# Recommender tower on one core: ScalarE's copies reordered, one pick moved between fills, front-with-gathered products taken by tile

## Chip, core and metric

One core of one Trainium2 chip runs the kernel. The metric is the device time of one execution in microseconds. The engines are TensorE (PE, its weight loads PEld), VectorE (DVE), ScalarE (ACT), GpSimd (POOL) and SyncE (SP); the last issues most of the DMAs. The kernel writes out each engine's program by hand and orders the engines among themselves with semaphores.

## What is computed

512 samples look up one row of 64 values in each of 39 tables. Only the sum of each row is used: 39 sums a sample, whose 741 pairwise products, with 16 dense values, go through three layers of weights.

```python
e = jnp.stack([tbl_0[ids[:, 0]], ..., tbl_38[ids[:, 38]]], axis=1)
s = jnp.sum(e, axis=-1)
z = s[:, _ROW] * s[:, _COL]          # all pairs of 39 fields
h = jnp.concatenate([z, dense_ctx], axis=1)
h = jnp.maximum(h @ W_top1 + b_top1, 0.0)   # 757 -> 512
h = jnp.maximum(h @ W_top2 + b_top2, 0.0)   # 512 -> 256
y = h @ W_top3                              # 256 -> 1
```

## The kernel before

The batch is cut into four tiles of 128 samples; a sample is a partition of the array z, which has 768 columns (16 dense, 741 products, padding) a tile. z is transposed in six chunks of 128 columns by TensorE and copied to z_t, since layer 1 contracts over these columns. Tiles 0 and 1 (EARLY) have one order of columns, tiles 2 and 3 (LATE) another; the first chunk is the same in both.

The 29 small tables (at most 1280 rows) are never gathered. They come whole into the core, the row sums of each group of four fields are made by VectorE (sum_rows, split_mid, split_low), and TensorE picks the row of each sample by a product with a one-hot matrix. For group g (0 to 7) the steps are: spread_rows (TensorE) and make_onehot (ScalarE); spread_cols (TensorE) and make_mask (ScalarE); pick (TensorE, needs the one-hots and the split sums of the group, and the masking of the group before); mask_picked (VectorE); add_up (TensorE); copy_sums (ScalarE), which puts the sums of the group's fields into s. The "fourth group" is g = 3; the front is groups 0 to 3, 16 fields.

The 10 big tables are gathered by 40 indirect DMAs, ten a tile, in the order of tiles, which GpSimd issues one behind the other. In tile 0 and tile 2 VectorE sums the ten rows of 64, in tile 1 ScalarE does (sum_big in its program: one activation with an accumulator for each field), in steps of 5, 2, 2 and 1 fields (STEPS), each step waiting for its own gathers. The last step signals big_summed[1]. In tile 3 VectorE works step by step.

Products: cross, within, diagonals and outer on VectorE write blocks of z. outer(EARLY, early["big", "front"], ...) makes the 160 products of the ten gathered fields with the 16 front fields, for tiles 0 and 1 at once (320 elements in a partition). It needs the gathered sums of both tiles, and chunk 1 of the two early tiles is complete with it; its signal makes early_rows 2.

TensorE's turn(k, ...) transposes chunks into one of two banks, each waited for by copy_turned or copy_tile (ScalarE), which signals z_copied. Turn 0 is chunk 0 of all four tiles and needs early_rows 1; turn 1 is chunk 1 of tiles 0 and 1 and needs early_rows 2 and all eight masks; turn 3 and turn 4 follow with late_rows 1 and early_rows 4. layer1_front is the layer-1 product of chunk 0 for all samples, in four output blocks n of 128; it needs z_copied 1 and the weights of chunk 0. fill(n) issues n products of a constant 128 x 128 matrix into a bank that nobody reads; they keep TensorE running.

Every engine takes its instructions in the written order, and a wait stops all that stands behind it on that engine. ScalarE's order around the change is: masks 5 and 6, the first five gathered sums of tile 1, mask 7, the copy of turn 0, the other five gathered sums, the copy of the sums of group 4, the copy of turn 1. VectorE's is: reduction of half of group 5, masking of group 4, reduction of its other half, split_mid(5), wait for the gathered sums of tiles 0 and 1, the outer product, then the low split of group 5 and further products. TensorE's is: masks' spreads and fills, turn 0, three fills, layer1_front block 0, pick(4), block 1, add_up(4), blocks 2 and 3, turn 1, pick(5).

Of the kernel before, what the change touches and what calls it, by code (L numbers as in the profile page):

```python
# [27 lines left out]
FRONT = 4  # L28
# [4 lines left out]
def plan(rows):  # L33

    big = [f for f in range(FIELDS) if rows[f] > SMALL_ROWS]
    small = sorted((f for f in range(FIELDS) if rows[f] <= SMALL_ROWS), key=lambda f: (-(-rows[f] // P), f))
    cols = [-(-rows[f] // P) for f in small]
    groups = [(f0, min(GROUP, len(small) - f0)) for f0 in range(0, len(small), GROUP)]
    assert len(groups) == 8 and groups[-1][1] == 1
    return small, big, cols, groups  # L40
# [44 lines left out]
def build(nc, rows, idx_big, ids_rep, tables, big_tables, dense, w1, w2, cuts, vectors, tail_rows, signs_c, ident_c, out):  # L85
# [5 lines left out]
    small, big, cols, groups = plan(rows)  # L91
    NS, NBIG, NG = len(small), len(big), len(groups)
# [12 lines left out]
    with ExitStack() as ctx:  # L105
# [3 lines left out]
        def sem(name):  # L109
            return ctx.enter_context(nc.semaphore(name))  # L110
# [53 lines left out]
        big_summed = [sem(f"big_summed{t}") for t in range(TILES - 1)]  # L164
        step_summed = sem("step_summed")
        dense_copied, early_rows, late_rows = sem("dense_copied"), sem("early_rows"), sem("late_rows")
# [7 lines left out]
        def halves(g):  # L174

            return sum(-(-n // 2) for _, n in groups[:g])
# [85 lines left out]
        def _(act):  # L262
# [11 lines left out]
            def make_mask(g):  # L274
                q = groups[g][1] * QUAD
                if g == 0:
                    act.wait_ge(vec_in, 16)
                act.wait_ge(col_spread, g + 1)
                nc.scalar.activation(col_mask[0:q, g, :], MASK[0:q, :], ACT.Relu,  # L279
                                     bias=vec[0:q, V_M:V_M + 1]).then_inc(mask_made, 1)  # L280

            def copy_sums(g):
                f0, n = groups[g]
                act.wait_ge(summed, g + 1)
                nc.scalar.copy(s[:, :, f0:f0 + n], sums[:, :, 0:n]).then_inc(s_copied, 1)  # L285
# [5 lines left out]
            def sum_big(t, k0, k1):  # L291
                for k in range(k0, k1):
                    a, b = STEPS[k]
                    act.wait_ge(gathered[t][k], 16 * (b - a))
                    for f in range(a, b):
                        i = nc.scalar.activation(rows_b[:, t, f, :], rows_b[:, t, f, :], ACT.Copy,  # L296
                                                 accum_out=s[:, t, NS + f:NS + f + 1])
                if k1 == len(STEPS):
                    i.then_inc(big_summed[t], 1)

            def copy_turned(k, out_z, width):
                act.wait_ge(turned, k + 1)
                nc.scalar.copy(out_z, TURN[k % 2][:, 0:width]).then_inc(z_copied, 1)  # L303
# [35 lines left out]
            make_mask(5)  # L339
            copy_sums(3)  # L340
            make_mask(6)
            sum_big(1, 0, 1)
            make_mask(7)
            copy_turned(0, z_t[:, 0, :], B)
            sum_big(1, 1, 4)
            copy_sums(4)
            copy_turned(1, z_t[:, 1, 0:2 * P], 2 * P)
            copy_turned(2, z_t[:, 2, 0:2 * P], 2 * P)
            copy_sums(5)
# [20 lines left out]
        def _(dve):  # L370
# [29 lines left out]
            def sum_rows(g, h):  # L400
                if g == 0 and h == 0:
                    dve.wait_ge(parts_zeroed, 1)
                dve.wait_ge(table_in[g][h], 16)
                for f, n, c in runs(fields_of(g, h)):
                    src = table[:, col0[f] * D:col0[f + n] * D].rearrange("p (f c d) -> p f c d", c=c, d=D)
                    nc.vector.tensor_reduce(parts[:, f:f + n, 0:c], src, AX.X, ALU.add).then_inc(rows_summed, 1)  # L406

            def upper(g, k):

                f0, n = groups[g]  # L410
                part = parts[:, f0:f0 + n, k * CMAX:(k + 1) * CMAX]
                return part, part.bitcast(bf16).rearrange("p f (c two) -> p f c two", two=2)[:, :, :, 1]

            def split_mid(g):
                whole, lead = upper(g, 0)
                dve.wait_ge(rows_summed, reduces[g])
                nc.vector.tensor_tensor(upper(g, 1)[0], whole, lead, ALU.subtract).then_inc(rest_made, 1)

            def split_low(g):
                whole, lead = upper(g, 1)  # L420
                dve.wait_ge(rest_made, g + 1)
                nc.vector.tensor_tensor(upper(g, 2)[0], whole, lead, ALU.subtract).then_inc(parts_made, 1)
# [10 lines left out]
            ALL, EARLY, LATE = slice(0, TILES), slice(0, 2), slice(2, TILES)  # L433

            def block_of(t, a, n, m):

                width = t.stop - t.start
                return z[:, t, a:a + n * m].rearrange("p t (j i) -> p t j i", j=n), [P, width, n, m]

            def outer(t, a, j0, n, i0, m):  # L440

                rows_z, shape = block_of(t, a, n, m)
                return nc.vector.tensor_tensor(rows_z, s[:, t, j0:j0 + n].unsqueeze(3).broadcast_to(shape),  # L443
                                               s[:, t, i0:i0 + m].unsqueeze(2).broadcast_to(shape), ALU.mult)
# [90 lines left out]
            within(ALL, early, 0, FRONT).then_inc(early_rows, 1)  # L535
            sum_rows(4, 1)
            split_mid(4)
            split_low(4)
            sum_rows(5, 0)
            mask_picked(4)  # L540
            sum_rows(5, 1)
            split_mid(5)
            dve.wait_ge(big_summed[0], 1)
            dve.wait_ge(big_summed[1], 1)
            outer(EARLY, early["big", "front"], NS, NBIG, 0, groups[FRONT][0]).then_inc(early_rows, 1)
            split_low(5)
            outer(EARLY, early["mid"], NS + FIVE, NBIG - FIVE, NS, FIVE)
            diagonals(EARLY, early, ("fives",), NS, FIVE, 2)
# [42 lines left out]
        def _(pe):  # L591
# [13 lines left out]
            def spread_cols(g):  # L605
                m, q, a = groups[g][1] * QUAD, g // 2 * QUAD, HIGH0 + g % 2 * P
                if g == 0:
                    pe.wait_ge(bits_made, 2)
                else:
                    pe.wait_ge(mask_made, g)  # L610
                nc.tensor.matmul(MASK[0:m, :], signs[q:q + QUAD, a:a + m], bits[q:q + QUAD, 2, :],  # L611
                                 start=True, stop=True).then_inc(col_spread, 1)

            def fill(n, into=SPARE):

                for _ in range(n):
                    nc.tensor.matmul(into[:, :], filler[:, :], filler[:, :].unsqueeze(1).broadcast_to([P, B // P, P]),  # L617
                                     start=True, stop=True)

            def pick(g):  # L620
                f0, n = groups[g]
                pe.wait_ge(onehot_made, halves(g + 1))
                pe.wait_ge(parts_made, g + 1)
                if g >= 1:
                    pe.wait_ge(masked_made, g)
                for j in range(n):
                    lead = parts[:, f0 + j, :].bitcast(bf16).rearrange("p (q two) -> p q two", two=2)[:, :, 1]
                    i = nc.tensor.matmul(PICK[j * QUAD:(j + 1) * QUAD, :], lead, onehot[:, f0 + j, :],  # L628
                                         start=True, stop=True)
                i.then_inc(picked, 1)  # L630

            def add_up(g):
                q, n = groups[g][1] * QUAD, groups[g][1]
                pe.wait_ge(masked_made, g + 1)
                if g >= 1:
                    pe.wait_ge(s_copied, g)
                for t in range(TILES):
                    i = nc.tensor.matmul(sums[:, t, 0:n], masked[0:q, g % 2, t * P:(t + 1) * P],  # L638
                                         signs[0:q, ADD0:ADD0 + n], start=True, stop=True)
                i.then_inc(summed, 1)  # L640
# [14 lines left out]
            def layer1(n, c, is_late, a, b, last=False):  # L655
                w = nc.tensor.matmul(low[n][:, a:b], w1_s[:, slot(c, is_late), n * P:(n + 1) * P], z_t[:, c, a:b],  # L656
                                     start=c == 0, stop=last, skip_group_check=True)
                if last:
                    w.then_inc(l1_done, 1)
# [3 lines left out]
            def layer1_front(n0, n1):  # L663
                pe.wait_ge(onehot_made, halves(NG))
                pe.wait_ge(w1_in[0], 16)
                pe.wait_ge(z_copied, 1)
                for n in range(n0, n1):
                    layer1(n, 0, False, 0, B)
# [91 lines left out]
            fill(2)  # L760
            spread_cols(4)
            add_up(2)
            fill(4)
            pick(3)
            spread_cols(5)
            fill(4)
            add_up(3)
# [10 lines left out]
            layer1_front(1, 2)  # L778
            add_up(4)
            layer1_front(2, NB1)  # L780
            pe.wait_ge(early_rows, 2)
            turn(1, [(0, 1), (1, 1)])
            pick(5)
# [132 lines left out]
```

## Time and profile before

| | |
|---|---|
| median of 3 runs | 68.93 us (68.85 to 69.03) |
| profiled execution | 69.45 us, span 67.5 us |
| TensorE busy | 61.5 us (91%), 330 instructions |
| VectorE busy | 42.1 us (62%), 119 instructions |
| ScalarE busy | 32.2 us (48%), 76 instructions |
| GpSimd busy | 39.5 us (59%), 46 instructions |
| layer-1 products (L656) | 24.0 us, 112 matmuls |
| fills (L617) | 19.4 us, 63 matmuls |
| HBM read | 14.55 MB, mean 216 GB/s |
| granted clock of TensorE, mean | 0.999 |

The profile is of one execution. Times in it count from the start of the span; the 1.95 us by which the execution is longer than its span lie outside it. "Idle before" is how long an engine stood still ahead of an instruction, and what released it. Matmuls overlap each other and the weight loads, so a TensorE record runs on behind the start of the next one. TensorE's busy share includes the fills, which compute nothing that is used.

### The profile page before, as it was taken

What the parts mean: (1) busy time and instruction counts of PE and PEld (TensorE: products, weight loads), DVE (VectorE), ACT (ScalarE), POOL (GpSimd) and SP (SyncE); (2) the same over time, 40 slices, a digit from 0 to 9 for tenths busy, and PEclk for the clock granted to TensorE, in tenths of its full rate; (3) what the DMA queues carried; (4) which work ended last, traced back from release to release, by engine and by line L of the source; (5) the groups of instructions that cost most, each with busy time, mean ns of one, the idle gap of its engine ahead of it and who ended that gap; (6) DMA issues with size and microseconds to landing.
All of it is one profiled execution on the core that took longest, in us unless ns stands there. A gap on an engine that the chain in (4) does not pass through costs nothing. (4 is left out here: it accounts for less than half of the span.)

```text
span 67.5 us, 1038 instructions
## 1 busy us (share of the span) xinstructions
PE 61.5 (91%) x330; PEld 34.2 (51%) x330; DVE 42.1 (62%) x119; ACT 32.2 (48%) x76; POOL 39.5 (59%) x46
## 2 busy tenths in 40 slices
PE   3998799999999999919998989999999999999960
PEld 1322122322233233504327846678888998996930
DVE  1002598899999469990999999838963054321320
ACT  0703999989999765495211212113255642010600
POOL 6078778678688688687687788687688600000000
PEclk9999999999999999999999999999999999999999
DMA  0989999999999999999999992111101010000000
GB/s 0 210 279 349 363 391 420 387 376 389 374 395 398 380 374 385 393 377 374 358 384 375 361 298 60 19 33 35 19 19 39 19 19 0 0 0 0 0 0 1
DMA packets 6762, 14.60 MB, mean 216 GB/s; under 512 B 1891, under 2 KB 2534, under 8 KB 6758
## 3 DMA queue, kind: packets, MB, share of 16 engines
q1 hardware_dynamic: 5046, 13.21, 53.6%
q0 software_dynamic: 1280, 1.31, 7.1%
q10 hardware_dynamic: 432, 0.03, 0.4%
q8 instruction: 2, 0.03, 0.2%
q14 instruction: 2, 0.02, 0.1%
HBM read 14.55 MB, written 0.00 MB: 216 GB/s over the span
## 5 line engine op out<-in xcount | busy, mean ns | idle before, releaser
L257 POOL DMA_INDIRECT rows_b<-in_big_table,idx x40 | 38.4, 959 | 13.6 <-issue 11.9
L656 PE MATMUL bank<-z_t,w_s 128*128 128x256 f32 (+2 forms) x112 | 24.0, 357 | 1.7 <-ACT z_t L303 1.7
L406 DVE TENSOR_REDUCE parts<-table 128x20 f32<-128x1280 f32 (+2 forms) x15 | 20.2, 1347 | 2.6 <-DMA table<-in_small_tables 2.5
L617 PE MATMUL bank<-filler 128*128 128x512 bf16 x63 | 19.4, 421 | 1.1 <-DVE filler L371 1.1
L656 PEld LDWEIGHTS bank<-z_t,w_s 128*128 128x128 f32 x112 | 16.9, 190 | 4.7 <-issue 3.6
L271 ACT ACTIVATE onehot<-bank 128x1024 bf16<-128x1024 f32 (+1 forms) x15 | 14.0, 1015 | 2.8 <-PE bank L601 2.8
L617 PEld LDWEIGHTS bank<-filler 128*128 128x128 bf16 x63 | 5.0, 104 | 8.8 <-issue 6.2
L303 ACT COPY z_t<-bank 128x256 f32<-128x256 f32 (+1 forms) x8 | 3.2, 395 | 9.6 <-PE bank L652 9.6
L710 PE MATMUL bank<-w_s,h 128*128 128x256 f32 x32 | 7.6, 381 | 0.0
L430 DVE TENSOR_TENSOR masked<-bank,col_mask 128x512 bf16<-128x512 f32 (+1 forms) x8 | 5.5, 686 | 3.2 <-PE bank L628 1.6
L443 DVE TENSOR_TENSOR z<-s 128x128 f32<-128x128 f32 (+11 forms) x23 | 6.0, 273 | 1.8 <-ACT s L285 1.6
L312 ACT ACTIVATE h<-bank,vec 128x128 f32<-128x128 f32 (+1 forms) x12 | 4.4, 402 | 4.9 <-PE bank L656 4.9
L279 ACT ACTIVATE col_mask<-bank,vec 128x512 bf16<-128x512 f32 (+1 forms) x8 | 5.6, 702 | 1.4 <-PE bank L611 1.3
L710 PEld LDWEIGHTS bank<-w_s,h 128*128 128x128 f32 x32 | 5.8, 190 | 0.6
L601 PE MATMUL bank<-bits,signs 32*128 32x512 bf16 x29 | 5.2, 399 | 0.5 <-ACT onehot L271 0.4
L652 PE MATMUL bank<-ident,z 128*128 128x128 f32 x24 | 4.6, 282 | 0.3 <-DVE z L443 0.3
L601 PEld LDWEIGHTS bank<-bits,signs 32*128 32x128 bf16 x29 | 1.3, 92 | 6.4 <-ACT onehot L271 3.8
L499 DVE TENSOR_TENSOR h<-bank,tail 128x256 f32<-128x256 f32 x3 | 1.3, 425 | 4.7 <-PE bank L710 4.7
L652 PEld LDWEIGHTS bank<-ident,z 128*128 128x128 f32 x24 | 3.0, 141 | 2.4 <-DVE z L443 1.3
L296 ACT ACTIVATE rows_b<-rows_b 128x64 f32<-128x64 f32 x10 | 2.4, 246 | 3.2 <-DMA rows_b<-in_big_table,idx 3.2
L307 ACT COPY z_t<-bank 128x384 f32<-128x384 f32 (+2 forms) x3 | 1.1, 372 | 5.5 <-PE bank L652 5.5
L474 DVE TENSOR_REDUCE s<-rows_b 128x2 f32<-128x128 f32 (+2 forms) x4 | 1.3, 315 | 3.8 <-DMA rows_b<-in_big_table,idx 3.8
(34 smaller groups left out, 30.9 us busy)
## 6 DMA issues: line engine op xcount, KB each, us to landing
table<-in_small_tables SPq DMA_DIRECT2D x9, 640.0 KB, 13.0
w_s<-in_w SPq DMA_DIRECT2D x11, 256.0 KB, 14.3
table<-in_small_tables SPq DMA_DIRECT2D x5, 512.0 KB, 7.5
rows_b<-in_big_table,idx POOLq DMA_INDIRECT x40, 5.5
w_s<-in_w SPq DMA_DIRECT2D x1, 512.0 KB
ids_s<-in_ids_rep SPq DMA_DIRECT2D x3, 128.0 KB, 6.7
table<-in_small_tables SPq DMA_DIRECT2D x1, 320.0 KB, 16.8
tail<-in_tail_rows SPq DMA_DIRECT2D x1, 256.0 KB, 12.3
```

The source lines that it names most:

```text
L257: nc.gpsimd.indirect_dma_start(rows_b[:, t, f, :], None, big_tables[f], bass.IndirectOffsetOnAxis(ap=idx[:, i:i + 1], axis=0)).then_inc(ga ...
L271: nc.scalar.activation(onehot[:, f0 + 2 * h:f0 + 2 * h + m, :], bank[h][:, 0:m, :], ACT.Relu).then_inc(onehot_made, 1)
L279: nc.scalar.activation(col_mask[0:q, g, :], MASK[0:q, :], ACT.Relu, bias=vec[0:q, V_M:V_M + 1]).then_inc(mask_made, 1)
L312: nc.scalar.activation(h1[:, n, a:b], low[n][:, a:b], ACT.Relu, bias=vec[:, V_B1 + n:V_B1 + n + 1]).then_inc(h1_made, 1)
L406: nc.vector.tensor_reduce(parts[:, f:f + n, 0:c], src, AX.X, ALU.add).then_inc(rows_summed, 1)
L430: nc.vector.tensor_tensor(masked[0:q, g % 2, :], PICK[0:q, :], col_mask[0:q, g, :], ALU.mult).then_inc(masked_made, 1)
L443: return nc.vector.tensor_tensor(rows_z, s[:, t, j0:j0 + n].unsqueeze(3).broadcast_to(shape), s[:, t, i0:i0 + m].unsqueeze(2).broadcast_to ...
L601: i = nc.tensor.matmul(low[j], signs[q:q + QUAD, k * P:(k + 1) * P], bits[q:q + QUAD, g // SLOTS, :], start=True, stop=True)
L617: nc.tensor.matmul(into[:, :], filler[:, :], filler[:, :].unsqueeze(1).broadcast_to([P, B // P, P]), start=True, stop=True)
L652: i = nc.tensor.transpose(TURN[k % 2][:, x * P:(x + 1) * P], z[:, t, c * P:(c + 1) * P], ident[:, :])
L656: w = nc.tensor.matmul(low[n][:, a:b], w1_s[:, slot(c, is_late), n * P:(n + 1) * P], z_t[:, c, a:b], start=c == 0, stop=last, skip_group_c ...
L710: w = nc.tensor.matmul(L2_BANKS[t][:, 0:N2], h1[:, n, t * P:(t + 1) * P], w2_s[:, n, :], start=n == 0 and t < TILES - 1, stop=n == NB1 - 1)
```

## The change

ScalarE makes the last mask and copies turn 0 before any of tile 1's gathered sums. Seven of these (steps 0 and 1) follow, then the copy of the sums of group 4, then the last three (steps 2 and 3). VectorE's product of front and gathered fields is taken in two instructions of 160 elements: tile 0's between split_mid(4) and split_low(4), behind big_summed[0], tile 1's in the old place, behind big_summed[1]; the second signals. TensorE's four fills between add_up(2) and pick(3) become two ahead of pick(3) and two behind it, and two new fills stand ahead of the wait for early_rows 2 and turn 1.

```diff
@@ -339,11 +339,11 @@
             make_mask(5)
             copy_sums(3)
             make_mask(6)
-            sum_big(1, 0, 1)
             make_mask(7)
             copy_turned(0, z_t[:, 0, :], B)
-            sum_big(1, 1, 4)
+            sum_big(1, 0, 2)
             copy_sums(4)
+            sum_big(1, 2, 4)
             copy_turned(1, z_t[:, 1, 0:2 * P], 2 * P)
@@ -535,14 +535,15 @@
             sum_rows(4, 1)
             split_mid(4)
+            dve.wait_ge(big_summed[0], 1)
+            outer(slice(0, 1), early["big", "front"], NS, NBIG, 0, groups[FRONT][0])
             split_low(4)
             sum_rows(5, 0)
             mask_picked(4)
             sum_rows(5, 1)
             split_mid(5)
-            dve.wait_ge(big_summed[0], 1)
             dve.wait_ge(big_summed[1], 1)
-            outer(EARLY, early["big", "front"], NS, NBIG, 0, groups[FRONT][0]).then_inc(early_rows, 1)
+            outer(slice(1, 2), early["big", "front"], NS, NBIG, 0, groups[FRONT][0]).then_inc(early_rows, 1)
             split_low(5)
@@ -760,8 +761,9 @@
             spread_cols(4)
             add_up(2)
-            fill(4)
+            fill(2)
             pick(3)
+            fill(2)
             spread_cols(5)
@@ -778,6 +780,7 @@
             add_up(4)
             layer1_front(2, NB1)
+            fill(2)
             pe.wait_ge(early_rows, 2)
             turn(1, [(0, 1), (1, 1)])
             pick(5)
```

## Rows read from the trace of the kernel before

**Rows 1.** Chain of waits in order of time: start us, us, what
```profile
40.32 0.16 DVE z L443
...
40.52 0.44 PE bank L652 x2
...
65.25 0.42 DVE h_w L504
```

**Rows 2.** Stretches: length, each engine's busy us (instructions), clock, DMA share, GB/s
```profile
27.00:30.40 3.40, 1.96 (x12) 1.01 (x11) 3.32 (x6) 2.49 (x14) 2.51 (x3) 1.00 1.01 383
...
34.70:40.50 5.80, 5.29 (x31) 3.73 (x30) 5.78 (x24) 1.16 (x4) 4.51 (x5) 1.00 1.00 350
```

**Rows 3.** Timeline, VectorE: start us, us, instruction [idle before <-releaser]
```profile
24.25 0.69 DVE L430 TENSOR_TENSOR masked<-bank,col_mask 128x512 bf16<-128x512 f32 x1 [1.59 <-PE bank L628]
...
31.93 0.69 DVE L430 TENSOR_TENSOR masked<-bank,col_mask 128x512 bf16<-128x512 f32 x1 [1.54 <-issue]
32.53 1.48 DVE L406 TENSOR_REDUCE parts<-table 128x20 f32<-128x1280 f32 x1
...
34.17 0.48 DVE L443 TENSOR_TENSOR z<-s 128x320 f32<-128x320 f32 x1
...
39.18 0.31 DVE L443 TENSOR_TENSOR z<-s 128x160 f32<-128x160 f32 x1
```

**Rows 4.** Timeline, TensorE's matmuls, from the last spread to the front product
```profile
26.72 0.38 PE L611 MATMUL bank<-bits,signs 32*32 32x512 bf16 x1
...
27.70 0.60 PE L652 MATMUL bank<-ident,z 128*128 128x128 f32 x4
28.14 0.81 PE L617 MATMUL bank<-filler 128*128 128x512 bf16 x3
30.39 1.10 PE L656 MATMUL bank<-z_t,w_s 128*128 128x512 f32 x2 [1.45 <-ACT z_t L303]
31.42 0.40 PE L628 MATMUL bank<-onehot,parts 128*32 128x512 bf16 x4
...
32.81 1.96 PE L656 MATMUL bank<-z_t,w_s 128*128 128x512 f32 x4
```

**Rows 5.** Timeline, TensorE's weight loads, last front product and turn 1
```profile
33.76 0.19 PEld L656 LDWEIGHTS bank<-z_t,w_s 128*128 128x128 f32 x1 [0.24 <-issue]
34.70 0.20 PEld L652 LDWEIGHTS bank<-ident,z 128*128 128x128 f32 x2 [0.75 <-DVE z L443]
```

**Rows 6.** Timeline, ScalarE, from the first gathered sum to the last
```profile
27.91 0.26 ACT L296 ACTIVATE rows_b<-rows_b 128x64 f32<-128x64 f32 x1 [1.36 <-DMA rows_b<-in_big_table,idx]
...
29.12 0.66 ACT L279 ACTIVATE col_mask<-bank,vec 32x512 bf16<-32x512 f32 x1
29.69 0.56 ACT L303 COPY z_t<-bank 128x512 f32<-128x512 f32 x1
...
33.16 0.26 ACT L296 ACTIVATE rows_b<-rows_b 128x64 f32<-128x64 f32 x1 [1.05 <-DMA rows_b<-in_big_table,idx]
33.33 0.19 ACT L296 ACTIVATION_READ_ACCUMULATOR rows_b<-rows_b 128x1 f32 x1
```

**Rows 7.** Gathers: all forty, then tile 1's fifth (21.0) and tenth (27.3)
```profile
DMA to landing us min/median/max: 2.4/5.5/6.8
...
L257 POOL DMA_INDIRECT rows_b<-in_big_table,idx x1: 944/944/944, 21.0 to 21.0; - x1
...
DMA to landing us min/median/max: 6.8/6.8/6.8
...
L257 POOL DMA_INDIRECT rows_b<-in_big_table,idx x1: 947/947/947, 27.3 to 27.3; - x1
...
DMA to landing us min/median/max: 5.9/5.9/5.9
```

**Rows 8.** Load of layer 1's weights for chunk 0: issue, and time to landing
```profile
L213 SPq DMA_DIRECT2D w_s<-in_w x1: 433/433/433, 11.8 to 11.8; - x1
...
DMA to landing us min/median/max: 15.8/15.8/15.8
```

## The prediction

> **What bounds the kernel now.** I read the chain of waits first. From 40.52 us to the last product on VectorE at 65.25 it is TensorE work without a gap; at 40.52 TensorE was released by VectorE, whose own products end just before [rows 1]. So everything that lets TensorE reach "turn 4" (the transposes at 40.52) earlier should reach the end. I then followed the engines backward from there. VectorE is the carrier between 34.17 and 40.5: the stretches show it busy 5.78 of 5.80 us from 34.70 on [rows 2]. It starts that stretch with the pair products of the front fields with the ten gathered fields, at 34.17, 0.48 us long [rows 3], and "turn 1" follows at 34.70, the weight load of which sat 0.75 us idle for VectorE [rows 5]. The question is what sets 34.17.
>
> Backward again. VectorE stood idle 1.54 us ahead of the masking at 31.93, which needs the picks of group 4; after it come the reduction at 32.53 and a short split, and the outer product at 34.17, so 1.64 us from 32.53 to 34.17 with nothing to wait for [rows 3]. The picks start at 31.42, right behind the first layer-1 product at 30.39, and that product waited 1.45 us for z_t, ScalarE's copy of "turn 0" [rows 4]. The transposes had run at 27.70, 0.60 us long [rows 4]. ScalarE copied them only at 29.69, because its order has the first five gathered sums, then the last mask, ahead of the copy; the sums waited 1.36 us for a gather and ran from 27.91 to 29.12, so 0.24 us for one of the five [rows 6]. So a gather that landed at 21.0 + 6.8 = 27.8 us [rows 7] holds up, through ScalarE's order, a copy that needs none of it. That is the wait that ends last.
>
> **Part 1, ScalarE's order.** The last mask needs only a spread, at 26.72 for 0.38 us [rows 4], so it can run at 27.1 to 27.8 (0.66 us long [rows 6]). The copy then finds turn 0 finished at 28.30 and the 0.05 us that such a copy starts behind its transposes; it takes 28.33 to 28.89 (0.56 us, [rows 6]). The layer-1 product started 0.70 us after the copy's start (30.39 against 29.69) [rows 4, 6]; now 29.03, **1.36 us earlier**. Its other needs are there: the three fills behind turn 0 end at 28.95 in the records [rows 4], and the weights of chunk 0 landed at 11.8 + 15.8 = 27.6 [rows 8]. Seven sums follow at 0.24 us, from 28.89 to about 30.6. The cost of delaying the first five is nil, as nobody reads any until the tenth is ready.
>
> The copy of the sums of group 4 now stands ahead of the last three sums. The picks move from 31.42 to 30.06; masking starts 0.51 us later as before (31.42 to 31.93) at 30.57 [rows 3, 4]. VectorE's idle time of 1.54 us shrinks to about 0.2 to 0.4, since its reduction of the fifth group, unhindered before, ends near 30.2 to 30.4. Adding up starts when the masking (0.69 us) ends, near 31.3, and lies within the gap of TensorE's products; the sums can be copied by 31.9, with the tenth gather still out. If the adding up were to come late, ScalarE would hold back three sums behind this wait; it has 33.2 - 31.9 = 1.3 us to spare.
>
> **The new limit.** The tenth gather of the second tile lands at 27.3 + 5.9 = 33.2 [rows 7]; ScalarE began the tenth sum at 33.16 after 1.05 us of waiting [rows 6]. With the read of the accumulator it ended at 33.52, where the earlier copies make no difference. Before, this was hidden, for VectorE came to its wait at 34.17. Now VectorE masks at 30.57, reduces from 31.17 and would be ready at 31.17 + 1.64 = 32.8. So it waits for the gather: start at 33.55.
>
> **Part 2, the product split by tile.** Tile 0's half (its gathered sums were ready long ago) is done in VectorE's earlier slack; only tile 1's is left behind the last gather. The nearest row of its size, 160 elements, is 0.31 us (39.18) against 0.48 us for both [rows 3]. The split costs 0.14 us in all, in time where VectorE would be idle, and takes 0.17 us off the critical step. It puts tile 0's half ahead of the low split of group 4, which the picks need: that split ends near 28.9 or, should VectorE not gain from part 3, 29.3, both ahead of 30.06. Turn 1 starts at 33.55 + 0.31 + 0.05 (the distance from 34.65 to 34.70 [rows 3, 5]) = **33.91**, against 34.70: 0.79 us earlier.
>
> **Part 3, fills and picks.** Picking group 3 two fills earlier lets the masking of it start earlier. The waiting there is 1.59 us on VectorE [rows 3]; a fill is about 0.21 us (three in 0.81 less the tail that overlaps [rows 4]), so VectorE gains 0.43 us, up to its next wait on the copied sums. Nothing on the path needs this, since turn 0 is held by TensorE's own stream. The number of fills there is unchanged; one more change between fill and other work costs TensorE 0 to 0.1 us, which would start the front at 29.13; the gather hides it. The two new fills ahead of turn 1 are extra: 0.43 us, at most 0.53. The distance from the first layer-1 product to the third is 32.81 - 30.39 = 2.42 us, and the last two pass in four records of 0.43 us, one weight load of 0.19 us and the 0.24 us ahead of it [rows 5], so in 1.71 us (1.96 in the records, with the tail) [rows 4]. With 29.03 TensorE is through at 33.16, with the fills at 33.6 to 33.7. Turn 1 is at 33.91, so **0.2 to 0.3 us of cover** is left. If that cover were gone, up to 0.53 us of fills would be on the path.
>
> **Behind turn 1.** From turn 1 to turn 4, VectorE, TensorE and ScalarE answer only to one another, so all moves by 0.79. Transfers that don't move: weights and tables of later stages, none of which is the last thing waited for behind 34.7 (from 34.70 to 40.50 VectorE is idle for 0.02 us of 5.80 in all [rows 2]), and the gathers of the last tile, which the chain of waits doesn't touch from 40.52 on [rows 1]. I carry all of 0.79 through, and D below has the case that it is given back.
>
> **A rule against it.** ScalarE's row gives 0.24 us from one sum to the next. The Trainium skill, "ScalarE: Activation LUTs", Rules for kernel authors, budgets about 0.3 us per ACTIVATE and 0.83 ns per element, an estimate of 0.35 us for these 64 elements. By it the last sum and its read would leave ScalarE later and turn 1 would be 0.2 to 0.3 us later; the trace has the real duration and doesn't agree, so the sum goes without it.
>
> **The sum.** Profiled execution: 69.45 us, span 67.50; predicted span 66.7 and 68.66 in all. The median of the timed runs, 68.93, is 0.52 below the profiled one, and I subtract from it: 68.93 - 0.79 = **68.14**.
>
> **Rivals.**
> *A, the gathers set both ends.* The old path hangs on the fifth gather of tile 1, the new one on the tenth. The fifth took 6.8 us, the longest of all forty, where the median is 5.5; the tenth took 5.9 [rows 7]. Where the fifth is quicker in the timed runs, the kernel before is already quicker there (and its median is 0.52 us under the profiled time), while the tenth may land as it does here. A gain of 0.79 - 0.52 = 0.27 is left: 68.66. With the tenth also 0.3 late nothing is left: 68.9. For it speaks the odd 6.8 us; against it that the timed runs lie within 0.18 us, and a profiled run may be slower for other reasons. The Trainium skill, "DMA: Bandwidth & Descriptors", Queues, rings and completion order, says that the DMA engines take turns between queues packet by packet; by that the landing depends on what the other queue holds. The trace agrees so far: 2.4 us at the least, and 5.9 and 6.8 us in the stretch where the DMA engines are busy all the time (share 1.01) [rows 2, 7].
> *B, TensorE as the bound.* If the tenth gather lands 0.3 us or more earlier, turn 1 starts when the fills are through, at 33.6 and no earlier: gain 1.1, 67.83. For it speaks the median of 5.5 us, under the tenth's 5.9 [rows 7]; against it, that the path needs a quicker tenth gather alone.
> *C, slower: the fills exposed.* Turn 1 can't start before the first layer-1 product plus 2.42 + 1.71 + 0.53 = 4.66 us. If that product doesn't move (30.39), this is 35.05 against 34.70: 0.35 slower, 69.28. It decides from a start later than 30.04, that is where less than 0.35 of the 1.36 us is won. Against it: I found no second wait under the copy, and the rows of turn 0 end 1.4 us before its copy.
> *D, no effect.* Turn 1 comes early, but a wait of VectorE for something that doesn't move, a table or a later gather, takes the gain back before turn 4 or turn 8: within 0.2 of 68.93. Against it: from 34.70 VectorE hardly waits at all [rows 2].
> The granted clock is no rival: it is 1.00, the 2.4 GHz level, in the stretch that holds nearly the whole 1.45 us gap and in the one from 34.70 [rows 2], and the change makes that gap shorter.
>
> **How the numbers follow.** Forecast, 68.14, own range 67.95 to 68.35: 0.58. A: 0.22, over two thirds of it still faster by more than 0.3% (0.21 us, about what a measurement of this kernel can tell from no change). B: 0.10. C: 0.05. D: 0.05. Faster 0.58 + 0.10 + 0.16 = 0.84; same 0.06 + 0.05 = 0.11; slower 0.05. The range runs from B's 67.8 to 68.7, which takes in A's 68.66.
>
> **What would show it.** In the changed kernel: the copy of turn 0 near 28.3 and the first layer-1 product near 29.0; VectorE's wait ahead of masking group 4 down to some 0.3 us; a new wait of VectorE, about 0.7 us, ahead of tile 1's product, released by ScalarE's last gathered sum at 33.5; turn 1 at 33.9; turn 4 at 39.7; from there the same row of TensorE pieces. Turn 1 started by fills rather than by VectorE would be B or C. If turn 1 is early and turn 4 is not, D. It is wrong if the copy starts late, or if the fifth gather lands before 27.4.

## The result and the profile after

Over 20 runs each, the changed kernel takes 68.64 us (68.09 to 69.59) and the kernel before 68.94 us (68.69 to 71.75): ratio 0.9949, 95% interval 0.9925 to 0.9972. It is faster, by 0.5%, where 1.1% was forecast. The three runs behind the 68.93 of the prediction are the first three of these 20 of before, so the median has hardly moved with the other 17. Times here and below are medians over all executions; the ratios, and the medians of spans, leave out executions that took over 1.5% longer than the fastest of the same kernel.

The profiled execution of the changed kernel takes 68.46 us with a span of 66.4 us, where 68.66 and 66.7 were forecast. Against the profile of before (69.45 and 67.5) that is 1.0 us; against the timed runs of before it is 0.5. So the profile of before is what has to be explained.

Chain of waits of the changed kernel (start us, us, what), to set beside [rows 1]:

```profile
39.20 0.16 DVE z L443
...
39.41 0.44 PE bank L653 x2
...
64.13 0.42 DVE h_w L504
```

From turn 4 on nothing has changed but the start: 24.72 us from 39.41 to VectorE's last product, against 24.73 from 40.52. The gain of 1.1 us in this pair of profiles lies wholly ahead of turn 4.

Timeline of TensorE's matmuls in the changed kernel (start us, us, instruction, idle before), the lines that answer to [rows 4]:

```profile
27.02 0.60 PE L653 MATMUL bank<-ident,z 128*128 128x128 f32 x4
27.45 0.81 PE L618 MATMUL bank<-filler 128*128 128x512 bf16 x3
28.38 1.10 PE L657 MATMUL bank<-z_t,w_s 128*128 128x512 f32 x2
29.41 0.40 PE L629 MATMUL bank<-onehot,parts 128*32 128x512 bf16 x4
...
30.80 1.96 PE L657 MATMUL bank<-z_t,w_s 128*128 128x512 f32 x4
32.60 0.59 PE L618 MATMUL bank<-filler 128*128 128x512 bf16 x2
33.59 0.44 PE L653 MATMUL bank<-ident,z 128*128 128x128 f32 x2 [0.39 <-DVE z L443]
```

The first layer-1 product has lost its wait of 1.45 us. Turn 0 itself is at 27.02, 0.68 us earlier than in [rows 4], although nothing ahead of it was made shorter: the two executions differ by that much (in the second profile of the changed kernel it is at 27.67).

ScalarE in the changed kernel, to set beside [rows 6]:

```profile
26.46 0.68 ACT L279 ACTIVATE col_mask<-bank,vec 32x512 bf16<-32x512 f32 x1 [0.60 <-PE bank L612]
27.65 0.58 ACT L303 COPY z_t<-bank 128x512 f32<-128x512 f32 x1 [0.51 <-PE bank L653]
...
30.98 0.17 ACT L285 COPY s<-bank 128x16 f32<-128x16 f32 x1 [1.07 <-PE bank L639]
31.47 0.26 ACT L296 ACTIVATE rows_b<-rows_b 128x64 f32<-128x64 f32 x1 [0.32 <-DMA rows_b<-in_big_table,idx]
...
32.82 0.26 ACT L296 ACTIVATE rows_b<-rows_b 128x64 f32<-128x64 f32 x1 [0.77 <-DMA rows_b<-in_big_table,idx]
32.99 0.19 ACT L296 ACTIVATION_READ_ACCUMULATOR rows_b<-rows_b 128x1 f32 x1
```

And VectorE, to set beside [rows 3]:

```profile
23.03 0.69 DVE L430 TENSOR_TENSOR masked<-bank,col_mask 128x512 bf16<-128x512 f32 x1 [1.13 <-PE bank L629]
...
29.92 0.69 DVE L430 TENSOR_TENSOR masked<-bank,col_mask 128x512 bf16<-128x512 f32 x1 [0.65 <-issue]
30.53 1.47 DVE L406 TENSOR_REDUCE parts<-table 128x20 f32<-128x1280 f32 x1
...
33.21 0.33 DVE L443 TENSOR_TENSOR z<-s 128x160 f32<-128x160 f32 x1 [0.97 <-ACT rows_b L296]
```

Here stands the forecast new limit: VectorE waits 0.97 us for ScalarE's last gathered sum, which in this execution waits for the tenth gather. The gathers, fifth and tenth of tile 1, to set beside [rows 7]:

```profile
L257 POOL DMA_INDIRECT rows_b<-in_big_table,idx x1: 940/940/940, 21.0 to 21.0; - x1
DMA to landing us min/median/max: 6.0/6.0/6.0
...
L257 POOL DMA_INDIRECT rows_b<-in_big_table,idx x1: 944/944/944, 27.3 to 27.3; - x1
DMA to landing us min/median/max: 5.5/5.5/5.5
```

### The profile page after: what moved, and what is told of

Read it like the earlier page. It is cut to its first block and busy times, and to the rows that moved or that the text cites. A ratio compares the mean times of both kernels' runs of the same rounds, so it can differ in the third digit from the quotient of the medians.

```text
span 66.4 us, 1042 instructions
## 1 busy us (share of the span) xinstructions
PE 61.6 (93%) x332; PEld 34.3 (52%) x332; DVE 42.5 (64%) x120; ACT 32.4 (49%) x76; POOL 39.6 (60%) x46
## 5 line engine op out<-in xcount | busy, mean ns | idle before, releaser
L443 DVE TENSOR_TENSOR z<-s 128x160 f32<-128x160 f32 (+10 forms) x24 | 6.2, 267 | 2.8 <-ACT s L285 1.6
L629 PE MATMUL bank<-onehot,parts 128*32 128x512 bf16 x29 | 3.2, 391 | 0.0
```

## The experiments

Theory 1: in the kernel before, the way to turn 1 already hangs on the gathers. How much ScalarE's order costs depends on the landing of the fifth gather, and the first profile had an unusually late one. Theory 2: the span gains the full 1.1 us every time, and time outside the span takes part of it back. Theory 3: the new fills cost time on the path. "Span" below, where it isn't said to be that of a profile, is the median of the spans of a kernel's timed runs; for the kernel before it was 66.8 to 66.85 in all four sets of comparison runs. The changed kernel itself ran again in the first of these sets only, so its 66.4 to 66.5 is compared across sets elsewhere.

**The kernel before again, twice, and the changed kernel again.** No edit.

> The kernel before, unchanged, to see its spread. Theory 1 (the gathers set both ends, and the first profile of before had a late fifth gather, 6.8 us): a new profile has it at about 6.0 us, its span is 66.8 to 67.1 in place of 67.5, and the spans of the timed runs lie there too. Theory 2 (the span gains the full 1.1 us in every run, and time outside the span takes it back in the changed kernel): spans again 67.4 to 67.6, time outside the span 1.5 us against 2.1 us in the changed kernel.

> The kernel before, a third profile. Theory 1: the fifth gather of tile 1 takes 5.4 to 6.2 us, not 6.8, the first layer-1 product starts at 28.8 to 29.5, VectorE waits for ScalarE's last gathered sum ahead of the 320-element product, span 66.5 to 67.0. Rival (the first profile was the typical one and the second the exception): 6.6 to 7.0 us, product unhindered at 34.1, span 67.5.

> The changed kernel, unchanged, on the same chip. Both theories: ratio 0.995, span 66.4 to 66.6. Theory 1: its span is about 0.4 us under that of the kernel before here. Theory 2: 1.0 us under it, with the time outside the span 0.6 us larger.

The kernel before: ratios to itself 0.9965 (0.9916 to 1.0013) and 0.9967 (0.9927 to 1.0006), spans 66.7 and 66.8. The changed kernel again: 68.45 us, 0.9907 (0.9866 to 0.9947), span 66.4, so 0.45 us under that of the kernel before in the same set. In the second profile of the kernel before, the fifth gather, TensorE, and VectorE read as follows, one view a fence:

```profile
L257 POOL DMA_INDIRECT rows_b<-in_big_table,idx x1: 940/940/940, 21.0 to 21.0; - x1
DMA to landing us min/median/max: 5.4/5.4/5.4
```

```profile
28.84 1.10 PE L656 MATMUL bank<-z_t,w_s 128*128 128x512 f32 x2 [0.94 <-ACT z_t L303]
...
33.70 0.44 PE L652 MATMUL bank<-ident,z 128*128 128x128 f32 x2 [0.47 <-DVE z L443]
```

```profile
33.15 0.49 DVE L443 TENSOR_TENSOR z<-s 128x320 f32<-128x320 f32 x1 [0.46 <-ACT rows_b L296]
```

This is the reading that decides. The fifth gather came even earlier than the 6.0 us that was expected (profile's span 66.5, where 66.8 to 67.1 was). In the unchanged kernel VectorE waits for the *tenth* gather too, and turn 1 starts at 33.70, where the second profile of the changed kernel has 33.70 as well. There it was the ninth gather that came last: issued at 26.1, it took 6.3 us, and the sum of the tenth, which had taken 5.5 from 27.4, followed without a wait. ScalarE in that profile:

```profile
32.46 0.26 ACT L296 ACTIVATE rows_b<-rows_b 128x64 f32<-128x64 f32 x1 [0.65 <-DMA rows_b<-in_big_table,idx]
...
32.95 0.24 ACT L296 ACTIVATE rows_b<-rows_b 128x64 f32<-128x64 f32 x1
```

So "the tenth gather" below stands for the last gathers of tile 1, whichever of them lands last.

In the third profile of before the fifth gather took 6.2 us:

```profile
L257 POOL DMA_INDIRECT rows_b<-in_big_table,idx x1: 944/944/944, 21.0 to 21.0; - x1
DMA to landing us min/median/max: 6.2/6.2/6.2
```

```profile
29.67 1.10 PE L656 MATMUL bank<-z_t,w_s 128*128 128x512 f32 x2 [1.24 <-ACT z_t L303]
...
33.98 0.44 PE L652 MATMUL bank<-ident,z 128*128 128x128 f32 x2
```

Set in order, the kernel before has:

| fifth gather, us to landing | first layer-1 product | turn 1 | span |
|---|---|---|---|
| 6.8 [rows 7] | 30.39 | 34.70 | 67.5 |
| 6.2 | 29.67 | 33.98 | 66.8 |
| 5.4 | 28.84 | 33.70 (tenth gather) | 66.5 |

With the first two the product follows the gather, and turn 1 follows the product by 4.31 us; in the third the tenth gather has taken over. In four profiles of kernels with the new order whose fifth gather is issued at the same time (20.9 to 21.1) it took 6.0 us (the changed kernel, shown above), 6.4, 6.1 and 6.2. The 6.8 is the longest of the seven. Theory 2 falls with this: the spans of the kernel before lie mostly at 66.6 to 67.0, and the 67.5 of the first profile is at their upper end (of 28 in the first set, one is longer). The changed kernel's spans are 66.2 to 66.6 there, a narrower spread, as fits a path on which the fifth gather no longer lies. For none of the timed executions is the landing of the gather on record; that the spread of the spans comes from it is read from the three profiles.

**ScalarE's order alone.**

```diff
-            sum_big(1, 0, 1)
             make_mask(7)
             copy_turned(0, z_t[:, 0, :], B)
-            sum_big(1, 1, 4)
+            sum_big(1, 0, 2)
             copy_sums(4)
+            sum_big(1, 2, 4)
```

> ScalarE's new order alone, without the split of the product, the moved pick and the new fills. Theory 1 (what the order can give is capped by the tenth gather): the 320-element product starts behind the last gathered sum like the split one, so turn 1 is 0.17 us later than in the changed kernel, and the time is 0.15 to 0.2 us above it, ratio 0.997 to the kernel before. Theory 3 (the new fills cost something on the path): as fast as the changed kernel or faster, ratio 0.995 or less.

68.76 us, 0.9935 (0.9898 to 0.9973), span 66.6, thus 0.2 above the changed kernel in the same set. In its profile the product waits 1.04 us for the sums and starts at 33.58 in its long form (the profiled execution is one of the longer ones, with a span of 66.9):

```profile
33.58 0.49 DVE L443 TENSOR_TENSOR z<-s 128x320 f32<-128x320 f32 x1 [1.04 <-ACT rows_b L296]
```

The first layer-1 product is at 28.68 without a wait: the first part does what it was said to do, and the tenth gather caps what it brings.

**The changed kernel without the two new fills.**

```diff
             layer1_front(2, NB1)
-            fill(2)
```

> The changed kernel without the two new fills ahead of turn 1. Theory 1 (turn 1 waits for the tenth gather through VectorE, and the fills are covered): same time as the changed kernel, turn 1 idle 0.8 to 0.9 us in place of 0.39. Theory 3 (the fills are exposed in the timed runs): 0.2 to 0.5 us faster than the changed kernel. Should the granted clock need them, it would be below 1.0 somewhere behind 33 us, and the time 1 us or more above.

68.34 us, 0.9908 (0.9867 to 0.9949), span 66.5: the same as the changed kernel. TensorE's own stream had its first layer-1 product at 29.04 here, as in the second profile of the changed kernel, so these two are compared. The idle time of the weight load ahead of turn 1 is larger and its place isn't (by the matmuls it is 0.31 us, where 0.8 to 0.9 was expected from the first profile, whose stream was 0.66 us earlier). The weight-load view has, without the fills:

```profile
33.73 0.20 PEld L653 LDWEIGHTS bank<-ident,z 128*128 128x128 f32 x2 [1.13 <-DVE z L443]
```

and with them, in the second profile of the changed kernel:

```profile
33.70 0.20 PEld L653 LDWEIGHTS bank<-ident,z 128*128 128x128 f32 x2 [0.34 <-DVE z L443]
```

Theory 3 falls. The granted clock was 1.0 in all its executions.

**One more gather ahead of tile 1's.** Both kernels get this edit, the additional gather writing a tile that nobody reads (its allocation, and a wait for it ahead of the last output, aren't shown). All gathers of tiles 1 to 3 are issued one step later:

```diff
             for t in range(TILES):
+                if t == 1:
+                    nc.gpsimd.indirect_dma_start(rows_x[:, :], None, big_tables[0], ...idx[:, 0:1]...).then_inc(extra_in, 16)
                 for k, (a, b) in enumerate(STEPS):
```

> The changed kernel with the same additional gather. Theory 1 (only the tenth gather sets turn 1): 1.1 to 1.3 us slower than the changed kernel, span near 67.7. Rival (TensorE, with its new fills, sets turn 1 in the timed runs): less by its slack, 0.7 to 1.0 us.

> The kernel before with one more gather (same rows as the first, into a tile nobody reads) ahead of tile 1's ten, so that GpSimd issues these one step of 1.25 us later. Theory 1 (the way to turn 1 hangs on tile 1's gathers in the kernel before too): 1.1 to 1.3 us slower than before, span near 68.1. Rival (in the timed runs of before TensorE's and VectorE's own work sets turn 1, with some slack under it): 0.5 to 0.9 us slower.

The changed kernel: 69.66 us, span 67.65, 1.2 us above 66.45. One step of 1.25 us of GpSimd passes to the end whole, as the theory says; VectorE's wait grows from 0.97 to 1.71 us, turn 1 stands at 34.75 and turn 4 at 40.56, 5.81 us behind it as before, so the later gathers of tiles 2 and 3 add nothing up to there.

```profile
34.37 0.33 DVE L450 TENSOR_TENSOR z<-s 128x160 f32<-128x160 f32 x1 [1.71 <-ACT rows_b L303]
```

The kernel before lost much more: 72.00 us, 1.0279 (1.018 to 1.0377), a ratio that rests on its two quickest executions. In one of six the granted clock was 1.0, with a span of 67.9, 1.1 above 66.8; in the other five its mean was 0.975 and the span 68.9 to 70.7. Its profile is of one of the five and is read in the last section. So the slope of 1.1 rests on one execution here.

**Two gathers fewer ahead of tile 1's.** Fields 5 and 6 of tile 0 are not gathered and take the sums of fields 0 and 1 (the sums' part of the edit isn't shown), so tile 0's results are other ones:

```diff
                 for k, (a, b) in enumerate(STEPS):
+                    if t == 0 and k == 1:
+                        continue
```

> The kernel before with two of tile 0's gathers left out (fields 5 and 6 of the ten take the sums of fields 0 and 1, so tile 0's products of these two are of other rows), so that tile 1's gathers are issued 2.5 us earlier. Theory 1: ScalarE and VectorE no longer wait for gathers of tile 1, turn 1 comes 1.0 to 1.3 us earlier, span near 65.6. Rival (own work sets it): under 0.4 us gained.

> The changed kernel with the same two gathers left out, with the same effect on tile 0's products. Theory 1: no wait for a gather is left, and TensorE sets turn 1 through the two new fills (rival B of the prediction): turn 1 at the first layer-1 product + 4.6 us, 0.4 to 0.6 us earlier than in the changed kernel, span near 66.0; it is then slower than the kernel before with the same gathers left out. Rival (the order of ScalarE gains by itself): as fast as that one or faster.

The kernel before: 68.44 us, 0.9894 (0.9851 to 0.9937), span 66.3, a gain of 0.5 us, half of the 1.0 to 1.3 expected. TensorE reached turn 0 late enough that the first layer-1 product was at 28.93, without a wait, and turn 1 followed it by the same 4.31 us as above (VectorE's product at 32.70, load of turn 1 at 33.24). One of its twelve executions took 98.17 us at a granted clock of 0.576; no other run did so, and nothing on record says why. The changed kernel: 68.36 us, 0.9877 (0.9814 to 0.9939), span 66.5, nothing gained over 66.45, where 0.4 to 0.6 was expected. Against the kernel before with the same edit its span is 0.2 us longer, as Theory 1 said, its time is not. With the gathers out of the way, the two fills are what stands before turn 1:

```profile
28.97 1.10 PE L666 MATMUL bank<-z_t,w_s 128*128 128x512 f32 x2
...
33.19 0.59 PE L627 MATMUL bank<-filler 128*128 128x512 bf16 x2
33.62 0.38 PE L662 MATMUL bank<-ident,z 128*128 128x128 f32 x2
```

No wait is noted ahead of turn 1. In the two profiles the first layer-1 product starts within 0.04 us of each other, and VectorE's masking of group 5 is at 34.86 with the fills and 34.54 without: 0.3 us for the fills, once they have no cover. That is rivals B and C of the prediction, reached on purpose.

The size of both gains was overrated for two reasons. The early part of TensorE's stream, which moved by 1.0 us between profiles (turn 0 at 26.66 to 27.70), was left out. And what is gained at turn 1 doesn't all arrive: from turn 1 to turn 4 the two take 6.25 and 6.19 us in place of 5.82, because VectorE stands idle for 0.40 and 0.90 us ahead of the masking of group 5, where it came without a wait before. In the edited kernel before, turn 1 is 0.46 us earlier than in the second profile of before (33.24 against 33.70) and turn 4 only 0.04 (39.49 against 39.53). The masking with the fills:

```profile
34.86 0.69 DVE L432 TENSOR_TENSOR masked<-bank,col_mask 128x512 bf16<-128x512 f32 x1 [0.90 <-issue]
```

What released it the profile doesn't name.

**The parts of the split and of the pick.** Without the split (both tiles in one product, behind the last sum), without the moved pick (four fills, then the pick), and each of the two alone in the kernel before. The edits that take them out of the changed kernel, the first and the second of the table:

```diff
-            dve.wait_ge(big_summed[0], 1)
-            outer(slice(0, 1), early["big", "front"], ...)
...
+            dve.wait_ge(big_summed[0], 1)
             dve.wait_ge(big_summed[1], 1)
-            outer(slice(1, 2), early["big", "front"], ...).then_inc(early_rows, 1)
+            outer(EARLY, early["big", "front"], ...).then_inc(early_rows, 1)
```

```diff
-            fill(2)
+            fill(4)
             pick(3)
-            fill(2)
```

> The changed kernel with the product taken for both tiles at once behind the last gathered sum, as before. Theory 1 (turn 1 hangs on the tenth gather, so what stands behind it counts in full): turn 1 0.15 to 0.2 us later than in the changed kernel, span 66.6 to 66.7 against 66.45. Rival (the split is worth nothing, TensorE's fills set turn 1): span 66.4 to 66.5.

> The changed kernel with the four fills ahead of the pick of group 3 again. Theory 1 (the move is worth nothing, VectorE's next waits absorb it): same span, 66.4 to 66.5. Rival (it brings some of the gain, through an earlier split of group 4): 0.1 to 0.3 us longer. The time outside the span has been 1.8 us in the kernels with the moved pick and 2.07 us in those without it: should it be the move that does this, it is 2.07 us here.

> The kernel before with the pick of group 3 moved between the fills and nothing else. Theory 1: no step on the path needs it, span as before, 66.8. The time outside the span was 2.07 us in the kernels with the old place and 1.8 to 1.9 us in most with the new one: if the move makes it, it is 1.85 us here and the time 0.2 us under before; if not, 2.07 us.

> The kernel before with the product taken tile by tile and nothing else. Theory 1 (before hangs on the fifth gather in some executions and on the tenth in others, and behind both the product counts in full): 0.1 to 0.2 us less span than before, 66.6 to 66.7, about half of what the whole change takes from it. Rival (ScalarE's order alone is the gain, as the first profile says): no less span than before.

| kernel | us | ratio to before | span |
|---|---|---|---|
| changed, no split | 68.66 | 0.9986 (0.9944 to 1.0029) | 66.7 |
| changed, pick not moved | 68.50 | 0.9939 (0.9905 to 0.9973) | 66.5 |
| before, pick moved | 68.68 | 0.9932 (0.9898 to 0.9967) | 66.6 |
| before, split | 69.08 | 0.9983 (0.9948 to 1.0018) | 66.7 |

The split is worth 0.2 us of span where the tenth gather is the limit (66.7 without it, 66.4 to 66.5 with it), which is the 0.17 of the prediction. The ratios of the first two rows have intervals that overlap, so this rests on the spans. In the kernel before it is worth 0.1, too little to be told from none. The moved pick is worth nothing in the span of the changed kernel, as was said; in the kernel before the 0.2 that it seems to take is hardly more than two sets of before differ by (66.7 to 66.85), and over all twelve executions the median span is 66.8. But the pick does something outside the span; see the last section.

**Work taken into the new wait.** VectorE now has about a microsecond of waiting ahead of tile 1's product and is the carrier right behind it. What needs no gather can go into the wait:

```diff
             split_mid(5)
+            split_low(5)
+            cross(EARLY, early, 4)
+            cross(LATE, late, 4)
             dve.wait_ge(big_summed[1], 1)
             outer(slice(1, 2), early["big", "front"], ...).then_inc(early_rows, 1)
-            split_low(5)
...
             layer1_front(2, NB1)
-            fill(2)
+            pick(5)
             pe.wait_ge(early_rows, 2)
             turn(1, [(0, 1), (1, 1)])
-            pick(5)
```

(The two cross lines further down are left out there.)

> The changed kernel with work that needs no gather taken into VectorE's wait for the tenth: the low split of group 5 and the products of group 4 with the groups below it for both pairs of tiles stand ahead of the wait, and TensorE picks group 5 ahead of turn 1 in place of the two new fills. Theory 1 (behind turn 1 VectorE is the carrier up to turn 4): turn 1 where it was, turn 4 0.4 to 0.55 us earlier, span 65.9 to 66.1, ratio to the kernel before 0.985 to 0.988. Rival (TensorE's own work between turn 1 and turn 4 binds as soon as VectorE is quicker): under 0.2 us gained.

68.02 us, 0.9886 (0.9838 to 0.9935), span 65.85: by the spans better than both kernels, by 0.6 us over the changed one, somewhat more than expected. Its six spans (65.7 to 66.1) all lie below those of the changed kernel (66.2 and more); by the ratios alone it can't be told from the changed kernel's 0.9907. VectorE and then TensorE:

```profile
32.21 0.20 DVE L422 TENSOR_TENSOR parts<-parts 128x40 f32<-128x40 f32 x1
32.33 0.48 DVE L443 TENSOR_TENSOR z<-s 128x128 f32<-128x128 f32 x2
33.13 0.45 DVE L443 TENSOR_TENSOR z<-s 128x160 f32<-128x160 f32 x2 [0.32 <-ACT rows_b L296]
...
33.97 0.69 DVE L430 TENSOR_TENSOR masked<-bank,col_mask 128x512 bf16<-128x512 f32 x1
```

```profile
33.51 0.44 PE L653 MATMUL bank<-ident,z 128*128 128x128 f32 x2 [0.48 <-DVE z L443]
...
36.63 1.97 PE L657 MATMUL bank<-z_t,w_s 128*128 128x256 f32 x8
38.44 0.69 PE L653 MATMUL bank<-ident,z 128*128 128x128 f32 x4
```

Turn 1 hasn't moved (33.51), and turns 3 and 4 run back to back from 38.44. In the changed kernel their weight loads had waited for VectorE:

```profile
38.66 0.20 PEld L653 LDWEIGHTS bank<-ident,z 128*128 128x128 f32 x2 [0.39 <-DVE z L451]
39.40 0.20 PEld L653 LDWEIGHTS bank<-ident,z 128*128 128x128 f32 x2 [0.54 <-DVE z L443]
```

The edit has three parts, and they weren't run one by one: the fills were worth nothing on their own (above), while what VectorE's order and the earlier pick of group 5 bring isn't told apart.

**The last gathered sum on VectorE.** In that kernel, the tenth sum is a VectorE reduction instead of ScalarE's activation:

```diff
-            sum_big(1, 2, 4)
+            sum_big(1, 2, 3)
...
-            dve.wait_ge(big_summed[1], 1)
+            dve.wait_ge(gathered[1][3], 16)
+            nc.vector.tensor_reduce(s[:, 1, NS + 9:NF], rows_b[:, 1, 9:10, :], AX.X, ALU.add).then_inc(big_summed[1], 1)
+            dve.wait_ge(big_summed[1], 2)
```

> The kernel with VectorE's work ahead of the wait, and the tenth gathered sum taken by VectorE itself (a reduction of 64 elements, 0.22 us) in place of ScalarE's activation and accumulator read (0.36 us and a hop). Theory 1 (everything behind the tenth gather counts in full): product 0.1 to 0.2 us earlier, span near 65.7 against 65.85. Rival (TensorE's own work from turn 1 on takes over): no gain.

68.13 us, 0.9838 (0.9787 to 0.9889), span 66.0 against 65.85: no gain that can be told, which is what the rival said, though in the profile it is VectorE, not TensorE, that takes over. VectorE came to the reduction without waiting:

```profile
32.74 0.48 DVE L443 TENSOR_TENSOR z<-s 128x128 f32<-128x128 f32 x2
33.15 0.21 DVE L549 TENSOR_REDUCE s<-rows_b 128x1 f32<-128x64 f32 x1
33.39 0.45 DVE L443 TENSOR_TENSOR z<-s 128x160 f32<-128x160 f32 x2
```

In this profile TensorE's first layer-1 product is 0.42 us later than in that of the kernel it is compared with (28.74 against 28.32), so VectorE came later too. Whether it would have waited in an execution with an earlier start isn't shown.

## Why the prediction was wrong

**The step that failed** is the sum: "The median of the timed runs, 68.93, is 0.52 below the profiled one, and I subtract from it: 68.93 - 0.79". The 0.79 was the distance from turn 1 in the profile, 34.70, to the place where the tenth gather would let it be, 33.91. The profiled execution had its fifth gather at 6.8 us; the other two profiles of the same kernel have turn 1 at 33.98 and 33.70. Taken from those, the same working gives 0.07 and less than nothing by 33.91; with the 33.59 and 33.70 that two profiles of the changed kernel show, it is 0.0 to 0.4. The timed runs agree: 66.8 to 66.85 us of span before, 66.4 to 66.5 after, a gain of 0.3 to 0.45 us. The median lying 0.52 us under the profiled time was itself the sign, and so was the prediction's own: it said that it is wrong if the fifth gather lands before 27.4, and in the other two profiles of before it landed at 26.4 and 27.2. Rival A named this mechanism and its time, 68.66, against 68.64 measured, and was given 0.22; it should have been the forecast. That its time fits so well is in part luck: the span of before is usually 0.65 to 0.7 us under that of the profile, not 0.52, and the changed kernel's is 0.2 to 0.3 us under the 66.7 of the forecast; the two nearly cancel.

**What stood.** The mechanism: the copy of turn 0 was held by gathered sums it doesn't need (wait of 1.45 us gone, first layer-1 product straight behind the fills). The places of the changed path in absolute terms: in its second profile, where turn 0 is at 27.67 as in [rows 4], the copy is at 28.31, the first layer-1 product at 29.04 and the masking of group 4 at 30.57, against 28.33, 29.03 and 30.57. Its end: turn 1 at 33.59 and 33.70 against 33.91, span 66.4 to 66.5 against 66.7, the difference being the last gathers (the tenth took 5.5 us in both, not 5.9). The new wait on VectorE, 0.97 and 0.43 us against 0.7 forecast. The masking wait, forecast "down to some 0.3 us", was 0.65, a miss that the gather hid. The split: 0.17 us forecast, 0.2 of span measured. The fills covered: in one profile TensorE stood idle for another 0.39 us behind them, in the other next to nothing, against 0.2 to 0.3 forecast. Everything behind turn 1 moved as one: 5.82 us from turn 1 to turn 4 before and after, so rival D did not come about here. It is not far off, as the runs with two gathers fewer show, where 0.4 us was given back ahead of turn 4.

**ScalarE's price.** The Trainium skill, "ScalarE: Activation LUTs", Rules for kernel authors, budgets about 0.3 us for an ACTIVATE whose bias is a pointer operand, and 0.83 ns per element: an estimate of 0.35 us for 64 elements. The gathered sums pass no bias, so the prediction held against the trace a figure for another form of the instruction. The trace has 0.24 us between starts in every profile here, and the sum was right to go by it.

**The landings.** The Trainium skill, "DMA: Bandwidth & Descriptors", Queues, rings and completion order, has the DMA engines change between queues by packets. The runs here don't show this. What they show is that the same gather of the same kernel took 5.4, 6.2 and 6.8 us in three executions, each in a stretch with a DMA share of 1.03.

## What to carry to other kernels

When the wait that is removed is released by a transfer, one profile doesn't give its size: take the transfer's landing from several executions, or price the gain from the spread of its kind (here 5.4 to 6.8 us, worth 1.0 us of span). If the timed median lies below the profiled time by as much as the gain in question, first ask whether the wait in the profile is the part that isn't there otherwise. And once a path ends in a transfer, look for work that would come behind it and can fill the new wait: here that brought 0.6 us of span, more than the 0.3 to 0.45 from shortening what comes ahead.

## What the runs showed of the hardware that was not expected

**The clock behind a long gap.** In the profile of the kernel before with one more gather, TensorE was idle for 3.35 us ahead of the first layer-1 product. This is the profile's page (the clock granted to TensorE in tenths of full speed, by slices of 1.75 us), and TensorE's timeline:

```profile
PEclk9999999999999999995599999999999999999999
```

```profile
31.43 1.86 PE L663 MATMUL bank<-z_t,w_s 128*128 128x512 f32 x2 [3.35 <-ACT z_t L310]
...
33.76 1.74 PE L663 MATMUL bank<-z_t,w_s 128*128 128x512 f32 x2
```

The clock was at its lower level (0.5, 1.2 GHz) in the slices from 31.5 to 35, and the product took 1.86 us where it takes 1.10. The span was 70.1 us. The gap of 1.45 us in [rows 4] went without this. So in that execution the wait cost more than its length; the changed kernel with the same edit ran at 1.0 in all six of its executions. The kernel before has the mean clock of 0.975 without the edit too, in 11 of 128 executions, with spans of 68.2 to 68.8 us; the kernels with ScalarE's new order have it in none of 105. That the removed wait is the cause there as well isn't shown, as none of those executions has a trace.

**Time outside the span.** The time by which an execution is longer than its span was 1.85 us or less in 48 of 92 executions of the kernels with the moved pick, and in 5 of 183 of the kernels with fill(4) ahead of the pick of group 3. Two single edits point the same way: in the kernel before with nothing but the pick moved it was 5 of 12, in the changed kernel with the pick moved back 0 of 12. The other executions lie between 1.9 and 3.4 us in both. So an edit that executes the same instructions in another order goes with a shorter time outside, and the traces, which begin and end with the span, can't show where it lies. Its cause stays open. What it adds to the timed gain is between nothing and 0.2 us: the median over all executions of the changed kernel was 2.09 us in the first 20 and 1.85 in the later twelve, against 2.08 in the kernel before. The rest is the 0.3 to 0.45 us of span; the ratio of 0.9949 is 0.35 us, and that of the later set, 0.9907, is 0.64.
